# A transformer block on one core: new order of small copies on ScalarE and VectorE, and gate and up tiles begun one quarter of a slot earlier

## The diff under test

ScalarE copies the row of maxima one unit later (behind unit 12 in place of unit 11), and so behind the high part of q's tile, which it takes out ahead of unit 12; one of its copies of the attention's output moves from unit 11 to 13 in slot 2. In slot 1 VectorE takes the low part of the last layer-norm tile ahead of `add_o`, and the reciprocal and the normalising of the output go from units 6 and 7 to 10 and 11; TensorE's wait for the layer norm is put behind the scores of unit 9. In the last three steps the up and gate tiles run one quarter earlier, one tile in each quarter: `("up", 1)` now stands in the last quarter of step 13, which was empty, and the last quarter of step 15 holds one gate tile where it held two. The copies that split the weights move with them, and the split of the down weights, which ScalarE did in one piece in step 14, is done in four pieces in step 15.

```diff
--- before.py
+++ after.py
@@ -42,21 +42,23 @@
 
 PROJECT_AT = {1: (0,), 2: (1,), 3: (2, 3)}
 MAX_UNITS, MAX_T_UNIT = (1, 6, 9, 13), 11
-SUM_UNIT, RECIP_UNIT, NORM_UNIT = 4, 6, 7
-O_HI_AT = ({9: (1,)}, {}, {9: (2,), 11: (1,)}, {9: (1,)})
+SUM_UNIT = 4
+RECIP_UNIT, NORM_UNIT = (6, 10, 6, 6), (7, 11, 7, 7)
+O_HI_AT = ({9: (1,)}, {}, {9: (2,), 13: (1,)}, {9: (1,)})
 O_LO_AT = ({10: (1,)}, {}, {10: (2,), 14: (1,)}, {10: (1,)})
 BN_AT, AGGR_AT = {2: (0,), 3: (1,), 14: (2, 3)}, 15
 NORMALISE_AT = {3: (0,), 10: (1,), 11: (2,), 14: (3,)}
 BN0_AT, AGGR0_AT, NORMALISE0_AT = {2: (0, 1), 3: (2, 3)}, 3, {7: (0,), 10: (1,), 11: (2,), 14: (3,)}
 LN_AT = {3: (0, 1, 2), 7: (3,)}
+DN_HI_AT = (2, 4, 5, 6)
 LN1_PE_AT = {8: 0, 10: 1, 12: 2, 14: 3}
 
 
 def windows(n):
 
     b, slot = divmod(n, GROUPS)
-    tail = {GROUPS * LAST + 1: (None, None, ("up", 0), None), GROUPS * LAST + 2: (None, None, ("up", 1), ("up", 2)),
-            GROUPS * LAST + 3: (("up", 3), ("gate", 0), ("gate", 1), None)}.get(n, (None,) * 4)
+    tail = {GROUPS * LAST + 1: (None, None, ("up", 0), ("up", 1)), GROUPS * LAST + 2: (None, None, ("up", 2), ("up", 3)),
+            GROUPS * LAST + 3: tuple(("gate", j) for j in range(J))}.get(n, (None,) * 4)
     first = (("v", TT * b + 2), ("o", TT * (b - 1)), ("o", TT * (b - 1) + 2), ("v", TT * (b + 1)))[slot]
     if (first[0] == "o" and b == 0) or (first[0] == "v" and first[1] >= NT):
         own = (None, None)
@@ -618,7 +620,7 @@
                             if u // GH == 1 and n:
                                 pe.wait_ge(sum_kept, n)
                             maxima(ahead, t)
-                    if slot == 1 and u == 2 * GH:
+                    if slot == 1 and u == 2 * GH + 1:
                         pe.wait_ge(ln_done, TT * (b + 2))
                     key = windows(n)[u // GH]
                     if key and u % GH in PROJECT_AT:
@@ -630,9 +632,6 @@
                             if n + 1 < NG:
                                 pe.wait_ge(m_done, TT * (n + 1) + 2 + u // GH)
                             transpose_x(b + 1, t, ps_ln[t])
-                    if n == NG - 1 and u >= 12:
-                        for k in range(2 * (u % 2), 2 * (u % 2) + 2):
-                            gate0(2 + (u - 12) // 2, k)
                     if n == NG - 1 and u in LN1_PE_AT:
                         t = LN1_PE_AT[u]
                         wait_free(pe, ("up", J - 1))
@@ -859,9 +858,10 @@
                 act.wait_ge(gu_loaded[j], 16 * (s + 1))
                 hi_of(gu_hi[:, j], gu_raw[:, j]).then_inc(gu_hi_done[j], 1)
 
-            def dn_hi_part(s):
+            def dn_hi_part(s, at=slice(0, J)):
+
                 act.wait_ge(dn_loaded, 16 * (s + 1))
-                hi_of(dn_hi[:], dn_raw[:]).then_inc(dn_hi_done, 1)
+                hi_of(dn_hi[:, at], dn_raw[:, at]).then_inc(dn_hi_done, 1)
 
             def keep_up(j):
                 src = wait_ready(act, ("up", j))
@@ -921,7 +921,7 @@
                         .then_inc(exp_done, 1)
                     if u == 1 and n:
                         keep_o(n - 1)
-                    if u == MAX_T_UNIT and n + 1 < NG:
+                    if u == MAX_T_UNIT + 1 and n + 1 < NG:
                         max_row(n + 1)
                     for back in O_HI_AT[slot].get(u, ()):
                         if n >= back:
@@ -929,13 +929,12 @@
                     if slot == 1 and u in LN_AT:
                         for t in LN_AT[u]:
                             ln_hi(b + 1, t, ps_ln[t])
-                    if n == GROUPS * LAST + 1 and u in (4, 11):
+                    if n == GROUPS * LAST + 1 and u in (5, 9):
                         gu_hi_part(0, u // 8)
-                    if n == GROUPS * LAST + 2:
-                        if u in (1, 6):
-                            gu_hi_part(0, 2 + u // 6)
-                        if u == 14:
-                            dn_hi_part(0)
+                    if n == GROUPS * LAST + 2 and u in (1, 6):
+                        gu_hi_part(0, 2 + u // 6)
+                    if n == NG - 1 and u in DN_HI_AT:
+                        dn_hi_part(0, slice(DN_HI_AT.index(u), DN_HI_AT.index(u) + 1))
                     if n == NG - 1 and u in LN1_PE_AT:
                         ln_hi(BATCHES + 1, LN1_PE_AT[u], ps_ln1, xn2T_hi[1])
 
@@ -1109,7 +1108,7 @@
                     .then_inc(gu_lo_done[j], 1)
 
             def dn_lo_part(s):
-                dve.wait_ge(dn_hi_done, s + 1)
+                dve.wait_ge(dn_hi_done, J + s)
                 nc.vector.tensor_tensor(dn_lo[:], dn_raw[:], dn_hi[:].bitcast(F32), ALU.subtract).then_inc(dn_lo_done, 1)
 
             for i in range(2):
@@ -1159,12 +1158,15 @@
                 for u in range(UNITS):
 
                     key = leaving(n, u)
+                    if slot == 1 and u == 8:
+
+                        ln_lo(b + 1, TT - 1, ps_ln[TT - 1])
                     if key and key[0] in ("q", "k"):
                         qk_lo(key)
                     elif key and key[0] == "o":
                         add_o(b - 1, key[1] % TT)
-                    if slot == 1 and u - 1 in LN_AT:
-                        for t in LN_AT[u - 1]:
+                    if slot == 1 and u == 4:
+                        for t in range(TT - 1):
                             ln_lo(b + 1, t, ps_ln[t])
                     if u == SUM_UNIT and n:
                         keep_sum(n - 1)
@@ -1172,9 +1174,9 @@
                         ahead, t = maxima_at(n, u)
                         if ahead < NG:
                             reduce(ahead, t)
-                    if u == RECIP_UNIT and n:
+                    if u == RECIP_UNIT[slot] and n:
                         reciprocal(n - 1)
-                    if u == NORM_UNIT and n:
+                    if u == NORM_UNIT[slot] and n:
                         normalise_o(n - 1)
                     for back in O_LO_AT[slot].get(u, ()):
                         if n >= back:
@@ -1189,11 +1191,11 @@
                     if slot == 0:
                         for t in (NORMALISE_AT if n else NORMALISE0_AT).get(u, ()):
                             normalise(b + 1, t)
-                    if n == GROUPS * LAST + 1 and u == 8:
-                        gu_lo_part(0, 0)
+                    if n == GROUPS * LAST + 1 and u in (7, 11):
+                        gu_lo_part(0, u // 8)
                     if n == GROUPS * LAST + 2:
-                        if u in (2, 8, 11):
-                            gu_lo_part(0, (2, 8, 11).index(u) + 1)
+                        if u in (2, 8):
+                            gu_lo_part(0, 2 + u // 8)
                         if u >= 12:
                             x_loaded(BATCHES + 1, u - 12)
                             x_stats(BATCHES + 1, u - 12, x_in[:, u - 12, :])
```

## The computation

```python
def lora_linear(x, W, b, Bm, Am):
    out = jnp.einsum('bld,od->blo', x, W) + b
    upd = jnp.einsum('blr,or->blo', jnp.einsum('bld,rd->blr', x, Bm), Am)
    return out + SCALING * upd
...
    q, k, v = (_split(lora_linear(x, W, b, Bm, Am)) ...)
    attn = jax.nn.softmax(jnp.einsum('bhqd,bhkd->bhqk', q, k) * SCALE, axis=-1)
    out = jnp.einsum('bhqk,bhkd->bhqd', attn, v)
    return lora_linear(out.transpose(0, 2, 1, 3).reshape(B, L, H * hd), Wo, bo, Bo, Ao)
...
    h = jax.nn.silu(jnp.einsum('bsh,hi->bsi', x, w_gate)) * jnp.einsum('bsh,hi->bsi', x, w_up)
    h_sparse = _sparsify_2to4(h)          # of each 4 neighbours the 2 largest by |h|
    return jnp.einsum('bsi,ih->bsh', h_sparse, w_down)
...
    x = x + attention(layernorm(x))
    x = x + feed_forward(layernorm(x))
```

## Baseline

| | us |
|---|---|
| kernel before, median of 3 (lowest to highest) | 972.21 (971.3 to 972.63) |
| the profiled execution, its own time | 971.15 |
| span in its profile | 969.2 |
| TensorE (PE) busy in the span | 936.5 (97%) |
| VectorE (DVE) busy | 613.4 (63%) |
| ScalarE (ACT) busy | 356.7 (37%) |
| GpSimd (POOL) busy | 308.3 (32%) |
| chain that ended last, share of PE | 87% |
| chain that ended last, share of DVE | 8% |

### Its profile

The page is one execution under the profiler, slowest core; times in us unless marked ns, Lnnn a source line. Parts: engine busy times, 40 slices in busy tenths (PEclk is TensorE's granted clock), DMA queues, the critical chain, the costliest instruction groups (busy, mean ns, idle before and its releaser), DMA issues.

```text
span 969.2 us, 11956 instructions
## 1 busy us (share of the span) xinstructions
PE 936.5 (97%) x4416; PEld 673.9 (70%) x4416; DVE 613.4 (63%) x753; ACT 356.7 (37%) x574; POOL 308.3 (32%) x241
## 2 busy tenths in 40 slices
PE   6998999999999999999999999999999999999998
PEld 4663455555555555557888888888888888888886
DVE  6767677767776778584886566545744565457437
ACT  3344555545555555564322422212313113221121
POOL 4446677676767676676100000000000000000000
PEclk9999999999999999899999999999999999999999
DMA  6512423352335236521201301001101002010112
GB/s 249 131 44 67 109 66 88 88 153 67 88 88 153 66 88 174 142 77 44 109 1 44 87 1 44 1 1 47 41 1 43 1 19 70 1 44 1 44 43 87
DMA packets 27304, 65.66 MB, mean 68 GB/s; under 512 B 4720, under 2 KB 4976, under 8 KB 25456
## 3 DMA queue, kind: packets, MB, share of 16 engines
q1 hardware_dynamic: 26592, 64.25, 23.3%
q10 hardware_dynamic: 656, 0.66, 0.2%
HBM read 32.25 MB, written 7.34 MB: 41 GB/s over the span
## 4 chain that ended last, share of the span: by engine, by line
PE 87%; DVE 8%; ACT 1%; issue 1%; POOL 1%; DMA 1%; ACTq 0%; POOLq 0%
PE bank L371 15%; PE bank L372 14%; PE bank L373 14%; PE max_banks L371 9%; PE max_banks L372 9%; PE max_banks L373 9%; PE bank L492 5%; PE bank L524 5%; DVE neg_max L1050 4%; PE max_banks L506 2%; PE max_banks L538 1%; PE bank L472 1%; DVE qk_parts L1043 1%; POOL p_sum L784 1%; PE max_banks L480 1%
## 5 line engine op out<-in xcount | busy, mean ns | idle before, releaser
L920 ACT ACTIVATE probs<-bank 128x512 f32<-128x512 f32 x256 | 150.3, 597 | 120.6 <-PE bank L492 120.3
L784 POOL TENSOR_TENSOR p_sum<-p_sum,probs 128x512 f32<-128x512 f32 x128 | 172.1, 1371 | 31.9 <-ACT probs L920 31.6
L1050 DVE TENSOR_REDUCE neg_max<-max_banks 128x4 f32<-128x2048 f32 x64 | 146.5, 2290 | 46.9 <-PE max_banks L506 46.7
L492 PE MATMUL bank<-stack 97*128 97x512 f32 x256 | 111.5, 440 | 4.4 <-DVE xnT_lo L1035 2.8
L784 POOL TENSOR_TENSOR p_sum<-probs 128x512 f32<-128x512 f32 x64 | 82.8, 1326 | 90.7 <-PE max_banks L538 78.7
L492 PEld LDWEIGHTS bank<-stack 97*128 97x128 f32 x256 | 48.7, 191 | 69.0 <-issue 29.2
L1223 DVE TENSOR_TENSOR h<-max_banks,silu 128x512 f32<-128x512 f32 x30 | 20.7, 691 | 92.8 <-PE max_banks L373 92.7
L801 ACT ACTIVATE hT_hi<-h 128x2048 fp32r<-128x2048 f32 x15 | 28.8, 1917 | 133.3 <-PE bank L373 85.1
L371 PE MATMUL bank<-xn2T_hi,gu_hi 128*128 128x512 f32 x192 | 74.8, 390 | 0.0
L371 PE MATMUL max_banks<-xn2T_hi,gu_hi 128*128 128x512 f32 x192 | 74.8, 390 | 0.0
L372 PE MATMUL bank<-xn2T_lo,gu_hi 128*128 128x512 f32 x192 | 74.7, 389 | 0.0
(11 more groups left out here) (173 smaller groups left out, 1984.0 us busy)
## 6 DMA issues: line engine op xcount, KB each, us to landing
stack<-qk_parts SPq DMA_DIRECT2D x192, 128.0 KB, 2.4
gu_raw<-w_gu_in SPq DMA_DIRECT2D x16, 512.0 KB, 3.7
x_in<-x_in SPq DMA_DIRECT2D x8, 512.0 KB, 5.2
x_res<-x_in SPq DMA_DIRECT2D x16, 256.0 KB, 3.0
dn_raw<-w_down_in SPq DMA_DIRECT2D x4, 1024.0 KB, 4.9
x_dram<-x_res SPq DMA_DIRECT2D x12, 256.0 KB, 2.4
x_in<-x_dram SPq DMA_DIRECT2D x6, 512.0 KB, 7.7
y<-x_dram SPq DMA_DIRECT2D x3, 1024.0 KB, 7.4
```

Source lines behind the costliest of these rows:

```text
L492: nc.tensor.matmul(ps_s[u % 2][:], held[0:STACK + 1, 1, j, kt * P:(kt + 1) * P], held[0:STACK + 1, 0, j, :], start=True, stop=True).then_i ...
L784: nc.gpsimd.tensor_tensor(p_sum[:, j, :], a, probs[:, kt % 2, j, :], ALU.add)\
L920: nc.scalar.activation(probs[:, kt % 2, j, :], ps_s[u % 2][:], ACT.Exp, scale=SCALE)\
L1050: nc.vector.tensor_reduce(neg_max[:, n % 2, t:UNITS:TT], max_banks[:], AX.X, ALU.max, negate=True)\
```

## Expected

The prediction took TensorE to bound the kernel where the change acts, so waits lost there come off the end: 3.2 + 2.8 + 3.5 = 9.5 us off 972.2 us gives 962.7 us, range 959 to 968 us.

## Measured

Faster: a run takes 0.89% less time than it did.

The changed kernel takes 963.59 us (962.32 to 964.28, four runs) against 972.24 us of the kernel before beside it: a ratio of 0.9911, 95% interval 0.9894 to 0.9928, or 8.65 us less. The profiled execution has a span of 961.0 us against 969.2 us.

A forecast was written before the change was run, and what follows sets the result against it.

The forecast's parts named there:

- q's waits: Attention steps: ten TensorE waits for the low part of q, 6.7 us together; about half counted as gain, 3.2 us.
- the layer norm: TensorE's waits for the last layer-norm tile, 2.8 us in three steps, nearly all go: 2.8 us.
- the empty quarter: Step 13: a tile there covers waits of 0.88 and 0.21 us and probably holds the clock: 3.5 of 4.4 us.
- that slot 0 would stay as it was: Slot 0: VectorE itself is late (reduction, output part, two normalisations), so only about half of q's 6.7 us was counted.
- The later copy of the row of maxima: Row ends about 1.3 us later, but TensorE's maxima come 1.28 us after its old end; should cost little.
- The strongest way to the other side: Maxima waits of some 0.7 us in 15 steps, clock still falls, only 6 us saved: 977 us; slower had chance 0.03.

## Looking back

### Why the prediction was right, and which term was not

The forecast of 962.7 us (959 to 968) held with 963.59 us. It was the sum of three terms, 3.2 us for q's waits, 2.8 us for the layer norm and 3.5 us for the empty quarter. The quarter gave somewhat more, the layer norm's waits went but not all of that gain lasted, and an assumption under q's term failed. That the sum came within 0.9 us of the measured time is in part luck.

**The main cause is the filled quarter of step 13.** The move of the up and gate tiles alone made the kernel before 4.5 us faster (ratio 0.9953, 0.9936 to 0.9969), half of the 8.65 us. Everything but the move gave 0.9955, and the two ratios multiply to 0.9908 where 0.9911 was measured, so the times give the move about the same worth with and without the rest. Before, TensorE had waited 1.09 us for exponentials in that quarter and then run 6.7 us at a granted clock of 0.51, the lower of its two levels, 1.2 GHz. With a tile there, in the full change, it waits 1.64 us for the tile's low part and then runs at 1.00. The prediction expected 3.5 of a possible 4.4 us. What is not settled is when the clock falls: with the tiles put back into their old places, and the rest of the change kept, the quarter was empty and the clock stayed at 1.00 in the one execution profiled, so that from unit 8 of step 13 to the end it took 581.0 us, against 585.6 us before and 580.2 us in the changed kernel. Its six executions took 963.75 to 968.26 us, and that one took 965.32 us.

**The wait for the late layer-norm tile went as forecast; in step 13 its gain did not last.** Reciprocal, normalising and the residual sum stood ahead of that tile on VectorE; moved behind it, TensorE's wait of 0.95 us in steps 5, 9 and 13 fell to 0.4 us in all, and these steps are 0.98, 0.98 and 0.96 us shorter between units 8 and 12: 2.9 us against 2.8 us forecast. In steps 5 and 9 that stays. In step 13 the up tile's wait of 1.64 us follows in the next quarter: with VectorE's old order in this slot put back alone, the kernel needs 593.7 us from the start of step 13 to the end, and the changed kernel 593.9 us. That run took 969.01 us (0.9984), 7.1 us more than the full change by ratios; in its profile steps 5 and 9 are 1.9 us of the loss and more time at half clock, 27.3 against 17.1 us, is 4.6 us. A wait's price is therefore not only its length.

**The step that failed: that slot 0 would stay as it was.** The prediction saw that in slot 0 (steps 0, 4, 8 and 12) VectorE itself is late for the low part of q's tile, counted no gain there, and took 3.2 us from the other slots. Those held 4.3 us of such waits, and with step 0 they gave 4.9 us of their steps' time: the waits of steps 1, 2, 5, 6, 9 and 10 are gone and that of step 0 fell from 0.52 to 0.18 us. With ScalarE's new order outside slot 0 alone the kernel was 5.0 us faster than with the old order in all steps (959.87 against 964.83 us). But in steps 4, 8 and 12 the wait grew from 0.63 to 1.59 us, 2.9 us together, and in two of them a stretch at half clock followed, some 3.1 us more. ScalarE's new order thus lost about 1.1 us by the two traces where a gain of 3.2 us was forecast. The times say otherwise: with that order alone put back the kernel was 1.2 us slower by medians and 3.5 us by ratios (0.9947 against 0.9911). And its worth hangs on VectorE's order in slot 1: with the old one there, the moved tiles gave 0.9953 alone and 0.9984 together with ScalarE's new order, 3.0 us slower, and their profiles have 10.2 and 27.3 us at half clock. So what this term is worth stays open; that the 3.5 us lie near the forecast is luck, since a larger gain in the other slots met a loss in slot 0 that was not counted.

The cause of the longer wait in slot 0 is GpSimd. With the row of maxima behind it, the exponential of unit 12 ends earlier, so GpSimd's sums run on without the 0.97 us in which they used to wait for it. In that gap VectorE's second normalising had taken about 0.5 us; beside a running sum it takes about 1.5 us. Taking most of GpSimd's sums out of these steps, and nothing else, brought the two normalisings from 2.91 to 1.00 us and the wait to nothing. Putting the row first again in slot 0 alone reopened the gap, gave 1.95 us and a wait of 0.63 us, and 959.87 us (0.9890). So VectorE's time for its queue of work in slot 0 was not a given, as the prediction took it; it changed with another engine's timing.

The Trainium skill, GPSIMD Engine Reference, section Specifications, says that GpSimd shares its SBUF interfaces with VectorE and contends with VectorE instructions in a two-port mode or with two SBUF inputs. The trace agrees for two SBUF inputs: the low part of the attention's output, which has two, took 0.74 us with GpSimd nearly idle and 1.43 us beside its sums, while q's low part, whose main input is in PSUM, took 0.75 and 0.74 us. The normalising, with one tile from SBUF, was slowed too, 1.00 us for two against 2.91 us; whether it runs in a two-port mode is not shown by any run here.

**The later copy of the row of maxima cost nothing, as forecast.** It ends at 99.70 us in step 1 and the maxima start at 100.05 us; the list of waits has none for the row. The strongest way to the other side, a wait of 0.7 us in each of 15 steps, did not come.

**What made up the rest.** Step 1 had 3.4 us less at half clock (1.4 us of its time), and the part ahead of step 0 was 0.5 us shorter. Neither was forecast, and neither is a sure gain: such stretches shift from one execution to the next, and the mean granted clock of the four executions of the changed kernel lay between 0.989 and 0.995. The balance of the two traces is then -5.4 (step 13 to the end: the tiles, and what is left of the layer norm there) - 2.0 (layer norm in steps 5 and 9) + 1.1 (q) - 1.4 (step 1) - 0.5 (start) = -8.2 us.

### What to carry to other kernels

Before an instruction is moved on one engine, ask which engine it releases earlier and what that engine will then run beside: here a copy that ScalarE put off by one unit closed a gap of GpSimd, and VectorE, whose order in that slot was untouched, became nearly three times slower on one instruction. A quarter with little matmul work next to full ones is worth filling with work that has to be done anyway, since it can cost more in clock than its waits show (here 6.7 us at a granted clock of 0.51 behind 1.09 us of waits). Price a reordering slot by slot, with the duration of each instruction in that slot, rather than by the total of a wait over all slots. And do not add up what two reorderings gain in waits: ScalarE's order made the kernel 3.0 us slower beside the old order of slot 1 and 3.5 us faster beside the new one, by ratios and each within about 2 us, and the profiles show the difference in the time at half clock.

### What the hardware showed that was not expected

- The normalising of 128x512 f32 on VectorE took about 0.5 us with GpSimd idle and 1.5 us beside its sums, a factor of nearly three, more than the factor of two of the instruction with two SBUF inputs (0.74 and 1.43 us).
- A wait of 1.59 us for q's low part was followed by a stretch at half clock in 7 of 9 places (the changed kernel, the run with the tiles put back, the run with slot 1's order put back), a wait of 0.63 us at the same places in none of 12 (the kernel before, the run with ScalarE's order put back, the one with the row first in slot 0, the one with the tiles alone). Yet a wait of 2.08 us in step 13, in the run with the tiles moved alone and in the one with slot 1's order put back, was followed by none, so the length of one wait does not decide it.
- The time at half clock up to the end of the attention steps was 17.1 us in the kernel before and in the changed one, at different places; removing it at one place did not lower the total of that profile. With the tiles moved alone it was 10.2 us.
